# A graph network with four residual norms: convolution flags spread by TensorE, sums of two node stages kept in PSUM, the last table filled during earlier stages

## The diff under test

In the convolution all flags are loaded once as 98 rows, made bf16, and spread over 128 partitions by a matmul into PSUM per block; the ReLU stays in PSUM, and the product with the factors reads it there. TensorE's program there is unrolled over all blocks. In the dense stage the sums are made in place in PSUM, ReLU and additions are fused into two VectorE instructions per half chunk (the halving moves into the weights and the bias once, in the setup), and a stage of the pipeline falls away. The last stage has a table of its own, m23, whose rows are filled with the biases during the two message stages before it (98 blocks in each, 512 rows per DMA, issued by ScalarE), so the predicated copy is gone; its scaled sums stay in PSUM.

```diff
+                for t in (g.conv1, g.root1, g.root1_b):
+                    ch.link(nc.vector.tensor_scalar(t[:, :], t[:, :], 0.5, None, ALU.mult))
...
@@ conv_phase @@
-        flags = b.sb("conv_flags", [P, 2, TB * P], F32, c)
+        flag_rows_b = b.sb("conv_flag_rows_b", [NB, TB * P], BF16, c)
+        flags = b.ps("conv_flags", [P, 2, 512], F32, c)
...
-                    load_row(sp, o.flags, flags, flags_in, blk, s)
...
-                    if had(blk):
-                        act.wait_ge(scanned, blk - 1)
-                    nc.scalar.activation(hid[:, s, :], pre[:, s, :], ACT.Relu, bias=g.conv_b[:, 0:1]).then_inc(hid_ready, 1)
+                    nc.scalar.activation(pre[:, s, :], pre[:, s, :], ACT.Relu, bias=g.conv_b[:, 0:1]).then_inc(hid_ready, 1)
...
+                def spread_flags(blk, q, turn):
+                    s = q % 2
+                    if had(blk):
+                        hold(pe, scanned, blk - 1, g.pe_tick)
+                    nc.tensor.matmul(flags[:, s, :], ident_b[:, blk:blk + 1].broadcast_to([NB, P]), flag_rows_b[:, :],
+                                     start=True, stop=True).then_inc(flags_ready, 1)
...
-                quads(pe, (0, turn_pair), (1, first_product), (3, second_product))
+                straight((0, turn_pair), (1, first_product), (1, spread_flags), (3, second_product))
...
-                    nc.vector.tensor_tensor(hid[:, s, :], hid[:, s, :], factors[:, s, :], ALU.mult).then_inc(msg_ready, 1)
+                    nc.vector.tensor_tensor(hid[:, s, :], pre[:, s, :], factors[:, s, :], ALU.mult).then_inc(msg_ready, 1)
...
@@ root_norm_phase @@
-        z = b.sb("l1_z", [P, 2, ITEMS, 2 * D], F32, c)
-        pre = b.sb("l1_pre", [P, 2, ITEMS, D], F32, c)
+        some = b.sb("l1_some", [P, ITEMS, D], F32, c)
-        xt_ps = b.ps("l1_xt_ps", [P, 2, 1024], F32, c)
+        xt_ps = b.ps("l1_xt_ps", [P, 1024], F32, c)
+        pre = b.ps("l1_pre", [P, 1024], F32, c)
...
-                        nc.vector.tensor_tensor(z[0:p, t, a:e], root_ps[0:p, a * 2 * D:e * 2 * D]
-                                                .rearrange("p (n f) -> p n f", f=2 * D), ms[0:p, s, a:e], ALU.add
-                                                ).then_inc(z_ready, 1)
+                        nc.vector.tensor_tensor(z, z, ms[0:p, s, a:e], ALU.add).then_inc(z_ready, 1)
+                        dve.wait_ge(z_ready, 2 * k + h + 1)
+                        nc.vector.scalar_tensor_tensor(some[0:p, a:e], z[:, :, 0:D], 0.0,
+                                                       packed[0:p, s, a * D:e * D].rearrange("p (n f) -> p n f", f=D),
+                                                       ALU.max, ALU.add).then_inc(some_ready, 1)
+                        dve.wait_ge(some_ready, 2 * k + h + 1)
+                        nc.vector.scalar_tensor_tensor(made, z[:, :, D:2 * D], 0.0, some[0:p, a:e], ALU.max, ALU.add
+                                                       ).then_inc(pre_ready, 1)
+                    center(k, s, tail)
...
-                    nc.vector.tensor_tensor(made, z[0:p, t, 0:n, 0:D], z[0:p, t, 0:n, D:2 * D], ALU.add).then_inc(both_ready, 1)
-                    dve.wait_ge(both_ready, k + 1)
-                    nc.vector.tensor_tensor(made, made, packed[0:p, s, 0:n * D].rearrange("p (n f) -> p n f", f=D), ALU.add
-                                            ).then_inc(pre_ready, 1)
...
-                    nc.scalar.activation(z[0:p, s % 2, 0:n], z[0:p, s % 2, 0:n], ACT.Relu, scale=0.5
-                                         ).then_inc(act_ready, 1)
...
-                chunks(dve, root_sum, center, variance, rows_out)
+                chunks(dve, root_sum, variance, rows_out)
...
-                chunks(act, load, None, pack, turned_rows, load_messages, relu, square, deviation, store)
+                chunks(act, load, None, pack, turned_rows, load_messages, square, deviation, store)
...
@@ norm_message_phase; in message_phase likewise @@
+                def fill_part(blk, q, turn):
+                    fill_rows(act, fill, blk, filled)
+                quads(act, (0, square), (1, deviation), (5, keep), (5, fill_part))
+                act.wait_ge(filled, 16 * NB)
...
@@ two_norms_phase @@
-                    nc.vector.tensor_scalar(without[0:p, s, 0:n], xs[0:p, s, 0:n, D + 1], float(EP), None, ALU.is_ge
-                                            ).then_inc(without_ready, 1)
-                    hold(dve, without_ready, k + 1, g.dve_tick)
-                    hold(dve, m_in[s], arrived(k, s), g.dve_tick)
-                    nc.vector.copy_predicated(ms[0:p, s, 0:n], without[0:p, s, 0:n].unsqueeze(2).broadcast_to([p, n, 2 * D]),
-                                              g.fill_2[0:p, 0:n]).then_inc(ms_ready, 1)
...
+                    sums = both[0:p, s, 0:n * D].rearrange("p (n f) -> p n f", f=D)
+                    nc.vector.tensor_tensor(sums, sums, stat[0][0:p, 2, s, 0:n].unsqueeze(2).broadcast_to([p, n, D]), ALU.mult
+                                            ).then_inc(scaled_ready, 1)
...
-                    nc.vector.tensor_tensor(made, made, ms[0:p, s, 0:n, D:2 * D], ALU.add).then_inc(mid_ready, 1)
+                    nc.vector.tensor_tensor(made, sums, ms[0:p, s, 0:n, D:2 * D], ALU.add).then_inc(mid_ready, 1)
...
+def fill_rows(eng, fill, blk, done):
+    table, tile, since = fill
+    if isinstance(blk, int) and since + blk == FILL_BLOCKS:
+        eng.dma_start(table[FILL_BLOCKS * TB * P:N, :].rearrange("(p n) f -> p n f", p=FILL_P),
+                      tile[0:FILL_P, 0:FILL_ITEMS, :]).then_inc(done, 16)
+    else:
+        eng.dma_start(table[bass.ds((blk + since) * (TB * P), TB * P), :].rearrange("(p n) f -> p n f", p=P),
+                      tile[:, 0:TB, :]).then_inc(done, 16)
...
-        two_norms_phase(b, g, order_s, x2, pairs, m1, out)
+        two_norms_phase(b, g, order_s, x2, pairs, m23, out)
```

More of the change, by code:

```diff
@@ L55 @@
 DROW = 4
+FILL_BLOCKS = 2 * NB - 1
+FILL_P, FILL_ITEMS = 32, 5
+assert N - FILL_BLOCKS * TB * P == FILL_P * FILL_ITEMS and TB <= ITEMS
 R1 = D + 4
@@ L86, in quads, with straight @@
             if k - lag < NB:
+                stage(k - lag, (k - lag) % 4, (k - lag) // 4)
+def straight(*stages):
+    for k in range(NB + max(lag for lag, _ in stages)):
+        for lag, stage in stages:
+            if 0 <= k - lag < NB:
                 stage(k - lag, (k - lag) % 4, (k - lag) // 4)
@@ L344, in _ @@
                                                            -1.0 / D, raw, ALU.mult, ALU.add))
+                dve.wait_ge(wloaded, 16 * g.n_loads)
+                for t in (g.conv1, g.root1, g.root1_b):
+                    ch.link(nc.vector.tensor_scalar(t[:, :], t[:, :], 0.5, None, ALU.mult))
                 for to, row in ((g.fill_1[:, :, :], g.root1_b), (g.fill_2[:, :, 0:D], g.l2b), (g.fill_2[:, :, D:2 * D], g.l3b)):
@@ L1519, in _, with message_phase @@
                 quads(dve, (0, scans), (2, finish))
-def message_phase(b, g, o, name, table, width, factor_at, weight, out, bias=None, scale_out=False, saved=None, also=None):
+def message_phase(b, g, o, name, table, width, factor_at, weight, out, bias=None, scale_out=False, saved=None, also=None, fill=None):
     nc = b.nc
@@ L1553, in message_phase @@
         zeroed = b.sem(name + "_zeroed", c)
+        filled = b.sem(name + "_filled", c)
         copies = 1 if also is None else 2
@@ L1602, in keep_sums @@
                         act.dma_start(rows_of(also, blk), stage[:, s]).then_inc(sent[s], 16)
-                quads(act, (0, keep), (2, keep_sums))
+                if fill is None:
+                    quads(act, (0, keep), (2, keep_sums))
+                else:
+                    def fill_part(blk, q, turn):
+                        fill_rows(act, fill, blk, filled)
+                    quads(act, (0, keep), (2, keep_sums), (2, fill_part))
+                    act.wait_ge(filled, 16 * NB)
                 for s in range(2):
@@ L1703, in conv_phase @@
         hid = b.sb("conv_hid", [P, 2, TB * P], F32, c)
-        flags = b.sb("conv_flags", [P, 2, TB * P], F32, c)
+        flag_rows = b.sb("conv_flag_rows", [NB, TB * P], F32, c)
+        flag_rows_b = b.sb("conv_flag_rows_b", [NB, TB * P], BF16, c)
+        ident_b = b.sb("conv_ident_b", [NB, NB], BF16, c)
         factors = b.sb("conv_factors", [P, 2, TB * P], F32, c)
@@ L1714, in conv_phase @@
         fac_stored = b.sem("conv_fac_stored", c)
-        flags_in = [b.sem(f"conv_flags_in{s}", c) for s in range(2)]
+        flag_rows_in = b.sem("conv_flag_rows_in", c)
+        flag_rows_ready = b.sem("conv_flag_rows_ready", c)
+        flags_ready = b.sem("conv_flags_ready", c)
         factors_in = [b.sem(f"conv_factors_in{s}", c) for s in range(2)]
@@ L1753, in _ @@
             def _(sp):
+                sp.dma_start(flag_rows[:, :], o.flags.rearrange("(r n) -> r n", r=NB)).then_inc(flag_rows_in, 16)
                 sp.wait_ge(fac_rows_ready, 1)
@@ L1765, in load_rows @@
                     if had(blk):
```

(69 more changed lines are left out.)

19 lines of the change are left out of this document (2 added, 17 removed).

## The computation

```python
# layer 1 (convolution, K = 2 stacks, T = 2 steps)
out = x
for t in range(2):
    out = einsum(out, init_weight if t == 0 else weight[t - 1])
    out = segment_sum(out[:, row, :] * norm, col, n)
    out = relu(out + einsum(x, root_weight[t]) + bias[t][:, None, :])
x = layernorm(x + out.mean(axis=0))
# layer 2
x = layernorm(x + segment_sum(w[:, None] * x[dst], src, n) @ W.T + b2)
# layer 3
x = layernorm(x + segment_sum(norm[:, None] * (x @ W3)[dst], src, n) + b3)
```

## The kernel as it stood

| | |
|---|---|
| time, median of 3 runs | 5129.35 us (5116.27 to 5132.23) |
| the profiled execution | 5131.57 us, span 5129.9 us |
| busy: GpSimd (POOL) | 3428.7 us, 67% |
| busy: VectorE (DVE) | 3040.6 us, 59% |
| busy: TensorE (PE) | 2508.2 us, 49% |
| busy: ScalarE (ACT) | 887.0 us, 17% |
| DMA | 804.32 MB, mean 157 GB/s |
| mean granted TensorE clock | 0.686 of full speed |

### Profiler output for the unedited kernel

One profiled execution on the slowest core, in us unless ns is written; L12 is line 12 of the kernel. 1 busy time (PEld: TensorE's weight loads), 2 busy tenths in 40 slices (PEclk: granted clock), 3 DMA queues, 4 the chain that ended last, 5 costly groups with the idle time before them and its releaser, 6 DMA issues. The chain is left out here.

```text
span 5129.9 us, 49744 instructions
## 1 busy us (share of the span) xinstructions
PE 2508.2 (49%) x8276; PEld 1640.0 (32%) x8276; DVE 3040.6 (59%) x5218; ACT 887.0 (17%) x2080; POOL 3428.7 (67%) x3173
## 2 busy tenths in 40 slices
PE   1001887845553333355555556545554555445444
PEld 0001555512221111233343444434443444322221
DVE  3787888734444444455555777754443666557677
ACT  1001222211111000122223444420000111011112
POOL 0001777677776777776675888847776777688885
PEclk9999995577775555677777767755555555566776
DMA  4582333356664444798896777645555555567675
GB/s 141 212 332 87 63 63 63 61 159 200 199 201 113 101 101 103 122 165 168 166 169 211 240 238 235 221 116 125 124 127 105 99 99 99 101 223 234 235 248 203
DMA packets 945967, 804.32 MB, mean 157 GB/s; under 512 B 606008, under 2 KB 771874, under 8 KB 945113
## 3 DMA queue, kind: packets, MB, share of 16 engines
q10 hardware_dynamic: 504074, 418.37, 26.7%
q1 hardware_dynamic: 340300, 274.18, 19.1%
q0 software_dynamic: 101504, 110.91, 14.4%
HBM read 471.19 MB, written 347.88 MB: 160 GB/s over the span
## 5 line engine op out<-in xcount | busy, mean ns | idle before, releaser
L1568 POOL DMA_INDIRECT p_got<-x,p_get x784 | 790.4, 1008 | 317.0 <-issue 213.2
L1405 POOL DMA_INDIRECT mlp_got<-e_rows,from_i x392 | 405.0, 1033 | 321.4 <-POOLq L153 202.2
L1932 POOL DMA_INDIRECT m<-t_staged,S_put_i_table x392 | 501.4, 1279 | 143.2 <-issue 111.3
L1932 POOL DMA_INDIRECT m<-l_staged,D_put_i_table x392 | 487.0, 1242 | 159.5 <-issue 111.5
L1746 POOL DMA_INDIRECT conv_pair<-sums,conv_get x392 | 422.4, 1077 | 185.1 <-issue 110.2
L1932 POOL DMA_INDIRECT m<-l_staged,S_put_i_table x392 | 404.3, 1031 | 141.3 <-issue 111.6
L1616 PE MATMUL p_turned<-ident,p_msg 128*64 128x128 f32 x784 | 203.4, 415 | 591.0 <-DVE p_msg L1655 591.0
L2366 POOL DMA_INDIRECT n_got<-sums,n_get x392 | 398.8, 1017 | 133.5 <-issue 119.2
L2039 PE MATMUL l_root_ps<-root,l_xt 128*128 128x256 f32 (+1 forms) x846 | 318.1, 548 | 260.9 <-DVE l_z L2055 260.9
L2559 PE MATMUL t_both<-t_x,ident 128*128 128x512 f32 (+1 forms) x242 | 180.8, 845 | 338.4 <-DVE t_m L2588 279.5
L2039 PEld LDWEIGHTS l_root_ps<-root,l_xt 128*128 128x128 f32 (+1 forms) x846 | 232.5, 289 | 350.4 <-issue 302.8
(11 more groups left out here) (408 smaller groups left out, 6080.1 us busy)
## 6 DMA issues: line engine op xcount, KB each, us to landing
m<-fill SPq DMA_DIRECT2D x60, 832.0 KB
l_m<-m ACTq DMA_DIRECT2D x60, 832.0 KB
t_m<-m ACTq DMA_DIRECT2D x60, 832.0 KB
x<-l_row ACTq DMA_DIRECT2D x60, 442.0 KB
l_x<-x ACTq DMA_DIRECT2D x60, 442.0 KB
m<-fill_m SPq DMA_DIRECT2D x60, 429.0 KB
l_m<-m ACTq DMA_DIRECT2D x60, 429.0 KB
x<-l_row ACTq DMA_DIRECT2D x60, 429.0 KB
```

Source lines behind the costliest of these rows:

```text
L1405: nc.gpsimd.indirect_dma_start(got[:, q, i, :], None, rows[:, :], bass.IndirectOffsetOnAxis(ap=from_i[:, at:at + 1], axis=0), bounds_check ...
L1568: nc.gpsimd.indirect_dma_start(got[:, q, i, :], None, table[:, :], bass.IndirectOffsetOnAxis(ap=get[:, at:at + 1], axis=0), bounds_check=l ...
L1932: nc.gpsimd.indirect_dma_start(table[:, :], bass.IndirectOffsetOnAxis(ap=o.put_i[:, at:at + 1], axis=0), staged[:, s, i, :], None, bounds_ ...
```

## On the chip

Faster: a run takes 4.2% less time than it did.

The changed kernel takes 4910.64 us (median; 4906.86 to 4917.53), against 5129.35 us before: a ratio of 0.9582, with a 95% interval from 0.9551 to 0.9613, or 219 us less. The profiled execution has a span of 4908.6 us.

What follows compares the result with a forecast made beforehand. Six stages with barriers between them, GpSimd busy for most of each, so savings add: last -85, dense -60, convolution -50, fills +10, sum -185 us, giving 4945 us, range 4865 to 5040.

Steps and rivals of the forecast that it cites:

- All four terms: Changes summed over the stages: last stage -85 us, dense stage -60, convolution -50, added fills +10, together -185 us.
- the excess: Last stage: transfers at 1.28 us against 1.03 in the first norm stage, read as GpSimd held up by two-SBUF-operand VectorE work.
- the remaining mean: Last stage: transfers expected at about 1.05 us after the change, saving 392 x 0.23 = 90 us of 664, 85 counted.
- The forecast's term for this stage: Dense stage: load waits (164 us) shrink, VectorE keeps 488 us of work plus fixed cost; 667 to about 605, 60 saved.
- Convolution: Convolution stage: one of two 256 KB broadcast loads a block disappears, a quarter of the traffic; 50 of 107 us counted.
- Fills: Third and fourth message stages: 51 MB of added fills, GpSimd four blocks ahead, charged 10 us in all.
- The strongest way to the other side: Fills drive both message stages to 633 us, GpSimd's excess has another cause and stays: about 5250 us; chance of slower 0.04.

## Afterwards

### Why the prediction was right, point by point

The forecast was 4945 us (4865 to 5040) and the time is 4911 us: 219 us saved where 185 were forecast. All four terms had the right sign, and all four were sized too low.

**The main cause: GpSimd is no longer held up in the last stage (-101 us, forecast -85).** Before, the 392 transfers with which GpSimd scatters rows took 1.28 us each, one behind the other, and set the pace of the stage, while VectorE idled for a third of it. After, they take 1.024 us: 392 x 0.255 = 100 us, which is the whole gain. The forecast read the excess as GpSimd waiting while VectorE works on two SBUF inputs, and that was shown: an additional 1.88 us instruction per chunk made transfers 1.23 us and the kernel 4990 us with both inputs in SBUF, and left 1.02 us and 4904 us with one input in PSUM. So VectorE's own length cost 7 us of the stage at most. The step that was mis-sized is the remaining mean, taken as 1.05 us where 1.02 was measured, and 85 us were counted of the 90 that it gave. No run took one of the instructions away alone. By the transfers that began inside each, about 58 us went with the predicated copy, 23 with the addition that now reads PSUM, and 19 with the product that makes the output row: it still has two inputs in SBUF, but lengthened the transfers by 16 us where it was 35.

The Trainium skill's page "SBUF — State Buffer", section "Who interferes with whom", says that a VectorE instruction with two SBUF inputs contends with a GpSimd instruction that reads SBUF. The trace agrees, by the 1.23 against 1.02 us. The same section infers that descriptor generation escapes such an instruction, since it needs the write interface only. These indirect transfers, whose row numbers lie in SBUF, did not escape it, and the measurement decides for them; a transfer of GpSimd without such numbers was not tried.

**Dense stage (-71 us, forecast -60): the load comes earlier, and the faster scatter lets that count.** The forecast said that VectorE waited because ScalarE issues a chunk's message load only after the sum of the chunk before, and that the fused sum loosens this. Shown: with one more wait that holds the load behind the preceding sum, and nothing else changed, the stage went from 596 to 654 us and VectorE's waits for loads from 62 to 116 us. The tempting explanation, that it was GpSimd's becoming faster here too (487 to 398 us busy), does not do alone: in the run with the held-back load GpSimd was as fast, and the stage only 13 us shorter than before (654 against 667). Nor does the earlier load do alone. With the sums in SBUF again GpSimd was busy 451 us, and the stage took 604 us and ended 27 us after its last scatter had started; with the scatter as slow as before, that last start alone comes at 612 us, so that the stage could hardly have ended before 639 us (an estimate from these two). The forecast's term for this stage left the scatter out: it took VectorE's 488 us of work and some fixed cost as what remains. That work is 512 us now, of 596. (From 667 to its 605 are 62 us, of which it counted 60.)

**Convolution (-55 us, forecast -50): less traffic.** The forecast counted 50 of the 107 us by which this stage was longer than the third message stage (108 by the rows), for the broadcast load of the flags that falls away. Loading the flags again into a tile that nobody reads brought back 39 us, and the wait of VectorE for its stores rose from 183 to 225 us. The remaining 16 us may be GpSimd's transfers, which fell from 1.08 to 1.00 us, the unrolled program of TensorE, or the load of the factors, which now waits for the product with them and no longer for the scan; none of these was tried.

**Fills (+14 us, forecast +10).** The biases are written into the last stage's table during the third and the fourth message stage. Without these writes the third message stage took 521 instead of 524 us and the fourth 540 instead of 554. The strongest way to the other side, that the fills make both stages as slow as the convolution (about 5250 us; its terms give 5221 or 5281, with the 60 us of the dense stage or without), did not come about, although the DMA share of the fourth rose to 0.85, near the 0.88 of the convolution before: the share alone does not tell what a stage waits for.

### What to carry to other kernels

Where GpSimd issues indirect transfers and sets the pace, look at the mean duration of one against the shortest, and at what VectorE runs when a long one begins; in the last stage here it was each time an instruction with two inputs in SBUF, and an instruction of the same length with one of them in PSUM held up nothing. Before crediting such a move, find which wait ends last in each stage: two stages of this kernel got the same faster transfers. In the last one they were the whole gain of 101 us; in the dense one they gave about 13 us by themselves and 71 only together with an earlier load. A broadcast load that can be made on the chip is worth replacing where stores wait behind it (39 us here), even if no engine waits for the load itself.

### What the runs showed that was not expected

In the fourth message stage the gathers' own packets took far more of the DMA engines' time once the fills ran beside them. Shares of the queue of GpSimd's transfers over 500 us of the stage, in the changed kernel (from 3800 us):

```profile
q0 software_dynamic: 11939, 12.25, 45.7%
```

and without the fills (the same stretch):

```profile
q0 software_dynamic: 12131, 12.44, 25.5%
```

The bytes are the same within 2%, and the time of their packets is 1.8 times as long, yet the stage lost 14 us only, with GpSimd four blocks ahead. In the third stage, with the same fills, this queue's share did not rise (15.3% before, 15.0% after, over 450 us). Why the two differ was not tried.

The hold-up goes one way only. In the last stage before, VectorE's predicated copy took 2.03 us and its additions 1.02 us whether a transfer was under way when they began or not. Of 64 transfers that had begun outside such instructions and were under way when one began, none took over 0.99 us. The 145 long ones ended 0.82 to 0.86 us after the instruction in which they had begun.
